# One-hot operands from doubled codes, and an f32 product as three bf16 products, in a four-layer graph network

### What does this kernel compute?

```python
def _L3_gnn_ref(x, edge_index, edge_weight, W):
    out = x @ W
    loop = jnp.arange(n)
    ei = jnp.concatenate([edge_index, jnp.stack([loop, loop])], axis=1)
    ew = jnp.concatenate([edge_weight, jnp.ones((n,))], axis=0)
    row, col = ei[0], ei[1]
    degree = jax.ops.segment_sum(ew, row, num_segments=n) + 1.0
    deg_inv_sqrt = degree ** (-0.5)
    norm = deg_inv_sqrt[row] * ew * deg_inv_sqrt[col]
    messages = out[col] * norm[:, None]
    return jax.ops.segment_sum(messages, row, num_segments=n)

edge_index = jnp.stack([src, dst])
x = _layernorm(x + _L0_gnn_ref(x, edge_index, ...))   # neighbours' sums, twice
x = _layernorm(x + _L1_gnn_ref(x, edge_index, ...))   # normalised sums, W, gamma, beta
x = _layernorm(x + _L2_gnn_ref(x, edge_index, ...))   # maximum over edges, feed-forward
x = _layernorm(x + _L3_gnn_ref(x, edge_index, edge_weight, L3_W))
```

### Which lines change?

ScalarE copies the codes of a whole group of packs with every value written twice, side by side, in bf16. VectorE's comparisons then read the value, the ramp and the output as pairs, so that the innermost step of every operand is one; the code operand is 76 wide instead of 75, and TensorE reads 75 of it. The loops over packs go by groups. In the last layer VectorE splits the f32 weights into a high, a middle and a low bf16 part, multiplies the found code by each of the three (`found` is written first, as before), and TensorE adds three bf16 products per chunk in PSUM instead of making one f32 product. For the first layer the split into three parts moves from GpSimd to TensorE and ScalarE: a pair is computed three times, with the parts found so far taken off by a product with a negative identity, and ScalarE writes each part to bf16. The feed-forward weights are loaded after the one-hots of layer two, and their memory serves as the fifth pack buffer until then. Memory is laid out anew (left out below), and ScalarE calls `double` for each group in layer two as in layer one.

```diff
...
@@ -488,7 +498,9 @@
-
+            sp.wait_ge(built_taken, 2 * RG * RS)
+            sp.dma_start(w_ffn1, ffn1_w).then_inc(loaded["ffn"], 16)
+            sp.dma_start(w_ffn2, ffn2_w.rearrange("(c p) f -> p c f", p=P)).then_inc(loaded["ffn"], 16)
             sp.wait_ge(starts_stored, 32)
@@ -565,25 +577,6 @@
-            done = [0]
-
-            def split(ins):
-
-                done[0] += 1
-                ins.then_inc(split_step, 1)
-                pool.wait_ge(split_step, done[0])
-
-            for j in range(-(-T // 2)):
-                a, b = 2 * j, min(2 * j + 2, T)
-                whole = stage_pair[:, a:b, :]
-                high, mid, low = (part[:, a:b, :] for part in split_pair)
-                pool.wait_ge(a_taken, AJ["pair", j] + 1)
-                split(pool.tensor_copy(high, whole))
-                split(pool.tensor_tensor(whole, whole, high, ALU.subtract))
-                split(pool.tensor_copy(mid, whole))
-                pool.tensor_tensor(low, whole, mid, ALU.subtract).then_inc(split_done, 1)
-
...
@@ -708,13 +701,18 @@
             pe.wait_ge(a_taken, AJ["h1i", G - 1] + 1)
-            for j in range(-(-T // 2)):
-                b = a_bank(("pair", j))
+            pe.wait_ge(neg_ready, 1)
+            for j, part in pair_parts:
+                b = a_bank(("pair", j, part))
+                if part:
+                    pe.wait_ge(a_taken, AJ["pair", j, part - 1] + 1)
                 for t in range(2 * j, min(2 * j + 2, T)):
...
                     mm = pe.matmul(o, cols_of(T3, t), coef[0][:, 2:4, :].rearrange("p a f -> p (a f)"),
-                                   start=False, stop=True)
+                                   start=False, stop=part == 0)
+                    for above in range(part):
+                        mm = pe.matmul(o, neg_ident[:, :], split_pair[above][:, t, :], start=False, stop=above == part - 1)
                 mm.then_inc(a_ready, 1)
@@ -743,7 +741,7 @@
                     mm = pe.matmul(bank[4 + i % CBANKS][:, c * CT:(c + 1) * CT], packs[i % OH][0][0:CE, c, :],
-                                   packs[i % OH][1][0:CE, c, :], start=True, stop=True)
+                                   packs[i % OH][1][0:CE, c, 0:CT], start=True, stop=True)
                 mm.then_inc(built, 1)
...
@@ -979,6 +977,7 @@
+            pe.wait_ge(loaded["ffn"], 32)
             hidden(0)
@@ -1010,12 +1009,13 @@
                 pe.wait_ge(wlow_ready[n % WRING], n // WRING + 1)
-                pe.wait_ge(wcode_ready[n % WRING], n // WRING + 1)
+                pe.wait_ge(wcode_ready[n % WRING], 3 * (n // WRING) + 3)
                 if n >= CBANKS:
...
                 for c in range(PACK):
-                    mm = pe.matmul(bank[4 + n % CBANKS][:, c * CT:(c + 1) * CT], low[0:CE, c, :], code[0:CE, c, :],
-                                   start=True, stop=True)
+                    for k in range(3):
+                        mm = pe.matmul(bank[4 + n % CBANKS][:, c * CT:(c + 1) * CT], low[0:CE, c, :], code[0:CE, k, c, 0:CT],
+                                       start=k == 0, stop=k == 2)
                 mm.then_inc(wbuilt, 1)
@@ -1087,15 +1087,17 @@
             act.activation(wt2i_neg[:, :], wt["2i"][:, :], ACT.Copy, scale=-1.0).then_inc(negated, 1)
+            act.wait_ge(consts_ready, 1)
+            act.activation(neg_ident[:, :], ident[:, :], ACT.Copy, scale=-1.0).then_inc(neg_ready, 1)
             take_groups("xT0", lambda g: T1[:, gcols(g)])
...
-            for j in range(-(-T // 2)):
-                n = 2 if 2 * j + 1 < T else 1
-                take(("pair", j), stage_pair[:, 2 * j:2 * j + n, :].rearrange("p t f -> p (t f)"), width=256 * n)
+            for j, part in pair_parts:
+                a, b = 2 * j, min(2 * j + 2, T)
+                take(("pair", j, part), split_pair[part][:, a:b, :].rearrange("p t f -> p (t f)"), width=256 * (b - a))
@@ -1109,6 +1111,16 @@
+            def double(turned_pair, g, i, first=False):
+
+                own = bass.ds(g * GC, GC)
+                for k, v in enumerate(turned_pair):
+                    act.activation(doubled[i][0:CE, k, :, :], v[0:CE, own].rearrange("p (c o) -> p c o", o=1)
+                                   .to_broadcast((CE, GC, 2)), ACT.Copy).then_inc(doubled_ready, 1)
+
+            act.wait_ge(a_taken, AJ["code", -(-MT // 4) - 1] + 1)
+            double(turned0, 0, 0)
+
@@ -1125,15 +1137,18 @@
-            act.wait_ge(split_done, -(-T // 2))
+            double(turned0, 1, 1)
             take_counts(0, 0)
+            double(turned0, 2, 0)
             take_counts(1, 1)
...
+                double(turned0, h * 2 + 1, 1)
                 act.wait_ge(group_stored[0], h * 16)
...
                 take_sums(0, h * 2 - 1, 1)
+                double(turned0, h * 2 + 2, 0)
                 act.wait_ge(group_stored[1], h * 16)
...
@@ -1248,7 +1269,20 @@
+            def double_weighted(q):
+                kind, g = divmod(q, WG)
+                a, n = g * WP * PACK, len(packs_of(q)) * PACK
+                act.activation(doubled_weighted[q % 2][0:CE, :, 0:n, :], of_chunks[kind][0:CE, :, a:a + n]
+                               .rearrange("p k (c o) -> p k c o", o=1).to_broadcast((CE, 5, n, 2)), ACT.Copy)\
+                    .then_inc(wdoubled_ready, 1)
+
+            act.wait_ge(turned_loaded, 64)
+            act.wait_ge(parts_ready, 1)
+            double_weighted(0)
+            act.wait_ge(parts_ready, 2)
             for q in range(2 * WG):
+                if q + 1 < 2 * WG:
+                    double_weighted(q + 1)
                 if q >= 2:
@@ -1461,22 +1495,38 @@
             dve.wait_ge(a_taken, AJ["code", -(-MT // 4) - 1] + 1)
-            each_low = iota_bf[0:CE, :].rearrange("p (o c) -> p o c", o=1).to_broadcast((CE, PACK, P))
-            each_code = iota_bf[0:CE, 0:CT].rearrange("p (o c) -> p o c", o=1).to_broadcast((CE, PACK, CT))
-
-            def one_hots(turned_pair, packs, n, u):
-                own = bass.ds(n * PACK, PACK)
-                for v, each, out_ap, width in ((turned_pair[0], each_low, packs[u][0], P),
-                                               (turned_pair[1], each_code, packs[u][1], CT)):
-                    v = v[0:CE, own].rearrange("p (c o) -> p c o", o=1).to_broadcast((CE, PACK, width))
-                    dve.tensor_tensor(out_ap[0:CE, :, :], v, each, ALU.is_equal).then_inc(pack_ready[u], 1)
-
-            for u in range(OH):
-                one_hots(turned0, packs0, u, u)
-            with dve.Fori(1, RG * RS // OH) as m:
-                for u in range(OH):
-                    dve.wait_ge(built, m * OH + (u - OH + 1))
-                    one_hots(turned0, packs0, m * OH + u, u)
+
+            def each(width):
+                return iota_bf[0:CE, 0:width].rearrange("p (o f two) -> p o f two", o=1, two=2)\
+                    .to_broadcast((CE, PACK, width // 2, 2))
+
+            def pairs(out_ap):
+                return out_ap[0:CE, :, :].rearrange("p c (f two) -> p c f two", two=2)
+
+            def values(pair, width):
+
+                return pair.rearrange("p c (o two) -> p c o two", o=1).to_broadcast((CE, PACK, width // 2, 2))
+
+            def one_hots(i, packs, n, u):
+                own = slice(n * PACK, (n + 1) * PACK)
+                for k, width in enumerate((P, CW)):
+                    dve.tensor_tensor(pairs(packs[u][k]), values(doubled[i][0:CE, k, own, :], width), each(width), ALU.is_equal)\
+                        .then_inc(pack_ready[u], 1)
+
+            def group_of_one_hots(i, packs, g, before, skip=0):
+
+                dve.wait_ge(doubled_ready, g * 2 + 2)
+                for n in range(skip, RS):
+                    if before is not None or n >= OH:
+                        dve.wait_ge(built, g * RS + (n - OH + 1))
+                    one_hots(i, packs, n, n % OH)
+
+            group_of_one_hots(0, packs0, 0, None)
+            group_of_one_hots(1, packs0, 1, 0)
+            with dve.Fori(1, RG // 2) as h:
+                group_of_one_hots(0, packs0, h * 2, 0)
+                group_of_one_hots(1, packs0, h * 2 + 1, 0)
+            group_of_one_hots(0, packs0, RG - 1, 0)
@@ -1682,22 +1732,19 @@
             make_keys()
+            dve.wait_ge(doubled_ready, RG * 2 + 2)
             for u in range(OH):
-                one_hots(turned1, packs1, u, u)
+                one_hots(1, packs1, u, u)
             for j in range(SORTED_FIRST):
                 exchange(j, True)
-            with dve.Fori(1, RS // OH) as m:
-                for u in range(OH):
-                    dve.wait_ge(built, m * OH + (RG * RS + u - OH + 1))
-                    one_hots(turned1, packs1, m * OH + u, u)
+            group_of_one_hots(1, packs1, RG, 0, skip=OH)
             dve.wait_ge(keep_all_loaded, 16)
...
                 .then_inc(rows_scanned, 1)
-            with dve.Fori(RS // OH, RG * RS // OH) as m:
-                for u in range(OH):
-                    dve.wait_ge(built, m * OH + (RG * RS + u - OH + 1))
```

(101 more changed lines are left out.)

### What did one profiled run look like?

The page is one execution under the profiler, slowest core; times in us unless marked ns, Lnnn a source line. Parts: engine busy times, 40 slices in busy tenths (PEclk is TensorE's granted clock), DMA queues, the critical chain, the costliest instruction groups (busy, mean ns, idle before and its releaser), DMA issues.

```text
span 3417.5 us, 39425 instructions
## 1 busy us (share of the span) xinstructions
PE 2131.6 (62%) x13469; PEld 1645.9 (48%) x13469; DVE 2778.4 (81%) x4173; ACT 638.3 (19%) x1150; POOL 1266.2 (37%) x1094
## 2 busy tenths in 40 slices
PE   4000699999957626333333333333585999999996
PEld 3000355555523314323222322222355999999996
DVE  8999999324999954888887888897438899989998
ACT  2000333200034401111111111111121222223221
POOL 4200300230009923777777777777540000003000
PEclk8555699997989965555555555555685999989998
DMA  1000121141400002555555555555400000001000
GB/s 47 0 0 13 60 102 68 44 167 46 170 7 14 0 19 72 150 155 148 150 151 152 149 147 150 148 147 153 98 25 0 1 1 1 1 1 40 1 1 20
DMA packets 158386, 240.99 MB, mean 71 GB/s; under 512 B 68579, under 2 KB 85621, under 8 KB 155822
## 3 DMA queue, kind: packets, MB, share of 16 engines
q10 hardware_dynamic: 59328, 108.03, 9.9%
q0 software_dynamic: 32832, 60.12, 7.6%
q1 hardware_dynamic: 66093, 71.03, 6.2%
HBM read 154.90 MB, written 84.17 MB: 70 GB/s over the span
## 4 chain that ended last, share of the span: by engine, by line
PE 38%; POOL 25%; DVE 21%; issue 12%; DMA 3%; ACT 0%; DVEq 0%; POOLq 0%; SPq 0%; ACTq 0%
POOL shared L607 19%; PE bank L1017 13%; PE bank L1024 8%; PE bank L769 6%; POOL T L634 6%; DVE sort_memory L1396 3%; DVE sort_memory L1397 3%; PE bank L772 3%; DMA shared<-table,idx 2%; PE bank L690 1%; PE bank L692 1%; PE bank L745 1%; DMA idx<-m_dram 1%; DVE sort_memory L1383 1%; DVE sort_memory L1371 1%
## 5 line engine op out<-in xcount | busy, mean ns | idle before, releaser
L607 POOL DMA_INDIRECT shared<-table,idx x816 | 823.5, 1009 | 350.2 <-issue 242.0
L852 PE MATMUL bank<-ident,shared 128*128 128x128 f32 x816 | 227.5, 434 | 679.4 <-DMA shared<-table,idx 679.4
L634 POOL DMA_INDIRECT T<-row_scan,last_row x50 | 221.6, 4433 | 876.4 <-DMA row_scan<-T 861.8
L1017 PEld LDWEIGHTS bank<-R 99*128 99x128 f32 x4200 | 543.0, 201 | 6.0 <-issue 3.3
L1017 PE MATMUL bank<-R 99*128 99x75 f32 x4200 | 533.3, 281 | 5.2 <-DVE R L1794 3.1
L852 PEld LDWEIGHTS bank<-ident,shared 128*128 128x128 f32 x816 | 146.1, 217 | 760.6 <-DMA shared<-table,idx 756.3
L1575 DVE TENSOR_TENSOR_SCAN shared<-shared,bank 128x512 f32<-128x512 f32 x204 | 261.1, 1280 | 185.5 <-PE bank L852 125.9
L1024 PE MATMUL bank<-shared,R 128*128 128x216 f32 (+1 forms) x1500 | 338.6, 356 | 0.0
L1791 DVE TENSOR_TENSOR R<-sort_memory,iota_bf 99x768 f32<-99x768 bf16 x350 | 334.1, 954 | 0.0
L1180 ACT ACTIVATE shared<-bank 128x512 f32<-128x512 f32 x204 | 121.8, 597 | 962.5 <-PE bank L860 953.5
L1256 ACT ACTIVATE shared<-bank 128x450 f32<-128x450 f32 x350 | 197.2, 563 | 550.3 <-PE bank L1017 550.3
(11 more groups left out here) (344 smaller groups left out, 2837.7 us busy)
## 6 DMA issues: line engine op xcount, KB each, us to landing
shared<-restart_max ACTq DMA_DIRECT2D x208, 256.0 KB, 3.7
scan<-shared ACTq DMA_DIRECT2D x204, 256.0 KB, 3.4
shared<-count_dram SPq DMA_DIRECT2D x10, 2812.5 KB, 9.9
count_dram<-shared SPq DMA_DIRECT2D x7, 2812.5 KB, 8.2
shared<-table,idx POOLq DMA_INDIRECT x816, 3.3
idx<-m_dram SPq DMA_DIRECT2D x204, 2.0 KB
T<-keep_rows SPq DMA_DIRECT2D x2, 1575.0 KB, 6.7
row_scan<-T SPq DMA_DIRECT2D x12, 256.0 KB, 3.1
```

The costliest lines, as they stand in the source:

```text
L607: pool.indirect_dma_start(rows[:, s, j, :], None, table_dram, bass.IndirectOffsetOnAxis(ap=idx[s][:, j:j + 1], axis=0))\
L634: pool.indirect_dma_start(whole_rows[:, t, :], None, row_scan, bass.IndirectOffsetOnAxis(ap=last_row[:, t:t + 1], axis=0))\
L852: mm = pe.transpose(bank[s][:, j:512:4], rows[:, s, j, :], ident[:, :])
L1017: mm = pe.matmul(bank[4 + n % CBANKS][:, c * CT:(c + 1) * CT], low[0:CE, c, :], code[0:CE, c, :], start=True, stop=True)
```

### How long did it take before?

| | before |
|---|---|
| time, median of 3 runs | 3419.88 us (3418.05 to 3422.87) |
| the profiled execution's own time | 3419.35 us |
| its span | 3417.5 us |
| busy share of the span: VectorE, TensorE, GpSimd, ScalarE | 81%, 62%, 37%, 19% |
| 0 to 150 us (sort): VectorE busy, GpSimd busy | 132.12 us, 63.46 us |
| 1000 to 1110 us (one-hots of layer two): VectorE busy, TensorE busy | 110.00 us, 77.75 us |
| 1240 to 1800 us (third layer): GpSimd busy, VectorE busy | 361.16 us, 436.72 us |
| 2750 to 3000 us (last layer): TensorE busy, VectorE busy, granted clock | 250.00 us, 234.74 us, 1.00 |
| chain that ended last, by engine: TensorE, GpSimd, VectorE | 38%, 25%, 21% |

### What happened to the run time?

The kernel now needs 8.8% less time.

| | before | after |
|---|---|---|
| time, median | 3421.38 us (4 runs, 3418.05 to 3434.43) | 3121.21 us (4 runs, 3118.08 to 3126.14) |
| ratio after to before | | 0.912, 95% interval 0.909 to 0.914 |
| span of the profiled execution | 3417.5 us | 3124.3 us |
| busy: VectorE, TensorE | 2778.4, 2131.6 us | 2440.3, 1943.1 us |
| chain by engine: TensorE, GpSimd, VectorE | 38%, 25%, 21% | 24%, 28%, 30% |

The account below looks back on a forecast made before the run. Bounds: VectorE in the sort and layer two's one-hots, TensorE in the last layer, VectorE close behind. Gains 30 (sort) + 27 (first groups) + 100 (rest of layer two) + 85 (last layer) - 8 (copies, splitting) = 234 us: 3186 us, range 3120 to 3275.

Parts of the forecast that it names:

- staked all on the step: All comparisons: VectorE takes two bf16 values at a time once inputs step by one; 555 and 395 ns, from 952 and 626.
- The sort: Sort at the start: taking the splits off GpSimd gives about 30 us, 71 instructions at some 0.4 us.
- Layers one and two: One-hot builds: first groups shorten by 15 and 12 us; layer two's six later groups give 75, freer gathers about 25.
- gathers no longer hung behind VectorE: Layer two: gathers no longer end behind VectorE, about 25 us more.
- TensorE's build: Layer two's six later groups: 150 builds of some 0.06 us within 22 to 24 us a group, instead of 35.
- the step that failed: Last layer: 350 packs at 1.85 to 1.9 us each, instead of 2.13, give 85 us.
- doubling and splitting: Doubling, splitting the weights and ScalarE's extra copies cost about 8 us.
- VectorE's cost of a pack: Last layer: five VectorE operations, 555 + 4 x 395 ns less the overlap, 1.8 us a pack.
- the overlap of neighbouring operations: Last layer: VectorE's five operations overlap a little, which brings 555 + 4 x 395 ns to 1.8 us.
- the margin of 0.05 to 0.1 us for TensorE: Last layer: packs put at 1.85 to 1.9 us, above VectorE's 1.8; three bf16 products should cost TensorE less than one f32.
- The strongest way to the other side: Pairs run at the old rate: last layer 3.1 us a pack, 340 us more, ending near 3730 us; chance of slower 0.06.

### Why was the prediction right in its mechanism and too small in its size?

**The main cause.** The kernel took 3121.2 us instead of 3421.4 because VectorE's comparisons and products on bf16 run at half the time per element once every operand steps by one innermost. From start to start an operation of 768 elements fell from 0.87 to 0.47 us and one of about 450 from 0.54 to 0.31, which is 1.04 and 0.51 ns an element: two values at a time. With the step alone set back to zero the kernel took 3256.9 us when that was done in layers one and two, and 3591.3 us when it was done in the last layer. Only the 30.5 us won in the sort have another cause, and in the last layer TensorE's cheaper products were needed as well. The forecast had staked all on the step, and that held. The Trainium skill, page "VectorE: DVE Perf Modes", section "What auto-detection actually checks", states that the engine takes a doubled mode if every tensor is 16-bit with a step of plus or minus one; the traces agree, with 0.47 us against 0.87 for the same instruction.

**The sort: right.** Forecast 30 us for taking the split off GpSimd, measured 30.5. With the split put back on GpSimd the kernel took 3151.1 us, and the search after the sort started at 338.4 us again instead of 307.7.

**Layers one and two: right, a little small.** The first group of layer one gave the 15 us forecast. Layer two gave 125.7 us where 112 were forecast (12 for its first group, 75 for the six groups after it, 25 for gathers no longer hung behind VectorE). TensorE became the limit as forecast, though only just: a group takes 20 us (from 993.3 to 1013.5, for one), where 22 to 24 were forecast, and VectorE alone would need 19.5. The term that was too large is TensorE's build, counted at 0.06 us a product: six products took 0.22 us after the change, and 0.23 already in the trace of before, 0.04 us each.

**The last layer: the step that failed, in size.** The forecast gave it 85 us for the packs, at 1.85 to 1.9 us each, less 8 us for doubling and splitting. Measured, the packs gave some 162 us, the split cost 7.9, and 27 were lost behind the last one-hot, which leaves 127.5. The term that was mis-sized is VectorE's cost of a pack, 1.71 us on average. The durations that the forecast worked out, 555 and 395 ns, were right: 0.55 and 0.39 us at the start of the layer. What was too small is the overlap of neighbouring operations, 67 ns in the forecast (1.8 us a pack) and some 85 measured (1.70 us), and the margin of 0.05 to 0.1 us for TensorE was not needed, since VectorE waited for TensorE for 0.4 us in the whole layer. The trace of before already had the right measure in its starts: 450 elements cost 0.54 us to the next start, 768 cost 0.87, so 1.04 ns an element over about 0.075 us; half of that slope gives 0.31 and 0.47 us and 1.72 us a pack. The rest lies in the time before: 762 / 350 = 2.18 us a pack over the whole layer, where the forecast had used the 2.13 of a steady stretch. Its first 14 packs took 36 us at a granted clock of 0.53 (2606 to 2645 us), TensorE's lower level of 1.2 GHz.

**What the forecast put at nothing: the gather's hang moved.** It expected the gathers to run freely in layer two, and they did, in 38 us from the first to the last. But in the last layer VectorE's gapless operations now held the first gather for 224 us and with it the other 24, and VectorE waited 33 us for their rows at the end. With a short pause of VectorE in 36 packs the kernel took 3091.8 us; the first gather then lasted 11 us and ended within 1 us of the first pause. So the hang cost about 30 us of the gain.

**The strongest way to the other side** was the old rate for the pairs, with 3.1 us a pack and an end near 3730 us. With the step set back in the last layer the pack took 3.04 us, as that rival priced it, and the kernel 3591.3 us; with the 136 us that the same edit cost in layers one and two, an estimate of both together is 3727 us. The price was sound, and the condition did not hold.

**Both halves of the last layer were needed.** TensorE was full before at 2.13 us a pack with f32 products. With its bf16 products made twice, which puts their cost back, the kernel took 3211.3 us and TensorE was busy in all 321 us of a stretch. So the pairs without the cheaper products would have met TensorE, and the cheaper products without the pairs meet VectorE, at 3.04 us a pack.

**The third layer.** It and what stands around it took 1328.0 us after and 1321.6 before, 6.4 more. In four profiled kernels that differ from the changed one in other layers only, the same stretch took 1316.9 to 1321.1 us. So these 6.4 us are no cost of the change that could be told from the spread between executions.

### What carries over to other kernels?

A comparison of broadcast values in bf16 can run at twice the rate if another engine writes each value twice beforehand, so that the innermost step is one on every operand; here the copies cost ScalarE little, 0.8 us for the 12 packs that share them in the last layer. Price back-to-back operations by their distance from start to start, not by their durations. When an engine is about to lose its last pauses, look for whoever gets through in them: here it was a gather issued by GpSimd, and a wait of 0.13 us a pack gave back some 30 us.

### What did the hardware show beyond that?

- VectorE's durations overstate what an operation costs, and they drift. In the last layer after the change the 456-element comparison lasted 0.39 us at 2449.7 us, 0.56 at 2600.3, 0.74 at 2810.0, 0.40 at 2821.0, behind a pause of 0.43 us, and 0.55 at 3047.8, at about 0.31 us from its start to the next throughout. With the step of zero in that layer it lasted 0.73 us at 2601.1 and 1.36 at 3508.0, at 0.54 from start to start. With TensorE as the limit (products made twice) the 456-element product stayed at 388 ns on average, where it had been 596 from 2500 to 2780 us.
- GpSimd's first gather hung for 167 us (layer two before), 166 us (layer two with the step of zero), 224 us (last layer after), 225 us (the same with the split put back on GpSimd) and 410 us (last layer with the step of zero), each time to the end of VectorE's comparisons, and for 11 us where pauses were put in. It hung at either rate of the comparisons. A gapless VectorE is not all of the condition. In the last layer before, gathers of 1.2 to 1.6 us passed between f32-writing operations that left no pause on VectorE's timeline (3089 to 3096 us). In layer two after, they passed once in two packs, though VectorE's timeline shows a pause of 0.4 us only once in 25 packs; there TensorE holds the packs to 0.79 us from start to start, where VectorE alone needs 0.78. What tells these cases apart was not tried.
- The Trainium skill, page "SBUF — State Buffer", section "Who interferes with whom", holds that a two-input operation contends only with GpSimd's reads and that descriptor generation was not seen to stall under it. Here a gather stalled under nothing but two-input operations, for 224 us, and the measurement decides; whether it was a read of GpSimd's that stalled, no run shows.
- The same section of the Trainium skill says that an operation with two SBUF inputs contends with a GpSimd instruction that reads SBUF. The sort agrees: 1111 ns on average for a maximum while GpSimd splits the pairs, 686 without that.
